# 16-bit high and low parts for the prefix of a linear attention, and another order of ScalarE's work

**Trace summary.** How to read it: one execution, slowest core, us unless ns; L and a number is a source line. 1 busy time by engine, 2 the same in 40 slices (tenths; PEclk the granted TensorE clock), 3 DMA queues, 4 the chain that set the end, 5 groups by cost and what they waited for, 6 DMA issues and landing times.

```text
span 392.1 us, 5640 instructions; the slowest of 8 cores (390.7 to 392.1 us)
## 1 busy us (share of the span) xinstructions
PE 382.8 (98%) x2070; PEld 311.7 (79%) x2070; DVE 292.4 (75%) x423; ACT 235.2 (60%) x413; POOL 75.1 (19%) x97
## 2 busy tenths in 40 slices
PE   8999999999999999999999999999999999999993
PEld 7888878888888888888888888889887888788652
DVE  3547994769889886889877688997789876665465
ACT  4579588787777688667668627353411566555300
POOL 1078922303414303044002000000001200000001
PEclk9999999999999999999999999999999999999998
DMA  8899633702766535053080741334000000000002
GB/s 206 278 251 320 232 79 105 234 14 61 209 180 194 162 71 198 2 129 102 38 250 18 219 158 55 107 106 110 0 0 2 3 3 0 2 0 2 2 27 80
DMA packets 12411, 41.25 MB, mean 105 GB/s; under 512 B 1376, under 2 KB 1632, under 8 KB 12256
## 3 DMA queue, kind: packets, MB, share of 16 engines
q1 hardware_dynamic: 12240, 40.83, 35.2%
q10 hardware_dynamic: 144, 0.07, 0.1%
HBM read 39.85 MB, written 1.05 MB: 104 GB/s over the span
## 4 chain that ended last, share of the span: by engine, by line
PE 79%; DVE 11%; issue 3%; ACT 3%; DMA 2%; POOL 1%; POOLq 0%; DVEq 0%; ACTq 0%
PE work L535 35%; PE state L535 20%; PE work L830 6%; PE state L830 5%; PE state L869 3%; PE work L555 3%; PE state L555 3%; PE work L869 2%; DMA stage_c<-w_ffn 1%; PE state L780 1%; DVE code_sum L1364 1%; DMA raw_first<-x_first 1%; DVE code_sum L1367 1%; DVE below L1347 1%; DVE codes L1349 1%
## 5 line engine op out<-in xcount | busy, mean ns | idle before, releaser
L535 PE MATMUL state<-kv_parts 128*128 128x512 f32 x336 | 83.6, 393 | 0.0
L535 PEld LDWEIGHTS state<-kv_parts 128*128 128x128 f32 x336 | 62.4, 188 | 12.7
L1266 DVE TENSOR_TENSOR kv_parts<-t,kv_parts 128x512 fp32r<-128x512 f32 x56 | 45.0, 809 | 22.6 <-ACT kv_parts L990 17.9
L983 ACT ACTIVATE t<-t,rest 128x512 f32<-128x512 f32 x33 | 23.8, 720 | 21.9 <-DVE t L1325 21.9
L535 PE MATMUL work<-w_t,x_odd 128*128 128x512 f32 x144 | 35.6, 389 | 0.0
L535 PE MATMUL work<-w_kv,x_even 128*128 128x512 f32 x138 | 33.5, 390 | 0.0
L535 PEld LDWEIGHTS work<-w_t,x_odd 128*128 128x128 f32 x144 | 27.0, 188 | 5.6
L535 PEld LDWEIGHTS work<-w_kv,x_even 128*128 128x128 f32 x138 | 25.8, 188 | 5.3
L535 PE MATMUL work<-w_t,x_even 128*128 128x512 f32 x120 | 29.6, 389 | 0.0
L990 ACT ACTIVATE kv_parts<-t 128x512 fp32r<-128x512 f32 x44 | 27.7, 630 | 1.1
L535 PE MATMUL work<-w_kv,x_odd 128*128 128x512 f32 x108 | 26.6, 391 | 0.0
(11 more groups left out here) (204 smaller groups left out, 792.8 us busy)
## 6 DMA issues: line engine op xcount, KB each, us to landing
rows<-x_rows SPq DMA_DIRECT2D x14, 512.0 KB, 6.9
x_raw<-x_pairs SPq DMA_DIRECT2D x12, 512.0 KB, 7.7
stage_r<-w_ffn SPq DMA_DIRECT2D x10, 512.0 KB, 7.5
stage_e<-w_ffn SPq DMA_DIRECT2D x8, 512.0 KB, 6.2
stage_s<-w_ffn SPq DMA_DIRECT2D x8, 512.0 KB, 6.2
stage_c<-w_ffn SPq DMA_DIRECT2D x8, 512.0 KB, 3.9
late<-w_late SPq DMA_DIRECT2D x6, 512.0 KB, 5.5
raw_vk<-w_vk SPq DMA_DIRECT2D x8, 256.0 KB, 6.8
```

The costliest lines, as they stand in the source:

```text
L535: mm = pe.matmul(dst, lhs(a), rhs(b), start=start and n == 0, stop=stop and n == 2, skip_group_check=True)
L983: act.activation(slot32(use), src, ACT.Silu, scale=rest[:, use[1]:use[1] + 1]).then_inc(quarter_silu, 1)
L1266: dve.tensor_tensor(parts_of(use, 1), slot32(use)[:, 0:cols], parts_of(use, 0).bitcast(F32), ALU.subtract).then_inc(lo_ready, 1)
```

**Timings so far.**

- time, median of 3 runs: 393.62 us (393.22 to 393.7)
- the profiled execution: 394.26 us, span of its slowest core 392.1 us
- granted TensorE clock: 0.994 to 0.998 on the eight cores
- TensorE busy: 382.8 us (98%)
- TensorE weight loads: 311.7 us (79%)
- VectorE busy: 292.4 us (75%)
- ScalarE busy: 235.2 us (60%)
- GpSimd busy: 75.1 us (19%)

**Task.**

```python
xn = rms_norm(x)
q, k, v = silu(xn @ Wq.T), silu(xn @ Wk.T), silu(xn @ Wv.T)
g = sigmoid(xn @ Wg.T)
# chunk by chunk of 64 tokens:
#   o = (q @ k.T * causal) @ v + q @ kv
#   kv = kv + k.T @ v
x = layernorm(x + (o * g) @ Wp.T)
wu, wg, wd = ternary_quant(W_up), ternary_quant(W_gate), ternary_quant(W_down)   # scale = mean(|W|)
out = layernorm(x + (silu(x @ wu.T) * (x @ wg.T)) @ wd.T)
```

**Change tried.** The parts of the prefix (x of pairs 1 to 11, their weights, T1 to T4, and k and v of all 28 chunks) become float16 instead of float32r. The weights and k, v are scaled by factors that are computed on the chip from the weights' sum of squares: statistics on VectorE, a small matmul that spreads the sum over the partitions, powers on GpSimd. The scales are taken back in `rest` and when the state is read. The high parts of the T blocks move from GpSimd to ScalarE, and 16-bit copies of three pairs of weight blocks are added (`high_pairs`, `low_pairs`). The copies of P1 and P6 and the sums of magnitudes change their places in ScalarE's list. The first four chunks, pair 0 and the own block keep float32r for their projections.

```diff
@@ buffers
-    (_, t_raw), (w_t,), ... [("w_t", [P, 2, 4, 2, D], F32R)],
+    (w_t, t_raw), ...       [("w_t", [P, 2, 4, 2, D], F16), ("t_raw", [P, 4, 2, D], F32)],
-        [("x_even", [P, 2, 7, HALF], F32R)],
+        [("x_even", [P, 2, 7, HALF], F16), ...],
+        [("x_plain", [P, 2, 4, HALF], F32R)],
-        [("kv_parts", [P, KV_SLOTS, 2, 2, D], F32R)])
+        [("w_pairs", [P, 2, 6, D], F16), ..., ("kv_parts", [P, KV_SLOTS, 2, 2, D], F16)])
@@ magnitudes
-SUMS = {0: [0, 1, 2, 16], 1: [3, 4, 17], 2: [5, 6, 7], 3: [18], 4: [8, 9], 5: [10, 11], 6: [14, 15, 19], 7: [12, 13], 8: [20],
+SUMS = {0: [0, 1], 1: [2, 16, 3, 4], 2: [5, 6, 7], 3: [17], 4: [8, 9], 5: [10, 11, 18], 6: [14, 15, 19], 7: [12, 13], 8: [20],
         9: [21], 10: [22], 11: [23]}
+def sums_at(q, place):
+    first = int(len(SUMS[q]) > 2)
+    return (SUMS[q][:first], SUMS[q][first:first + 1], SUMS[q][first + 1:])[place]
@@ sync
         sp.wait_ge(traw_ready, 4)
+        sp.wait_ge(wpairs_lo, 3)
@@ tensor
+            if (kind, c) == PLAIN[0]:
+                pe.wait_ge(total_ready, 1)
-            return lambda b, k: w_kv[:, K_, b, first + k, :]
+            return lambda b, k: w_pairs[:, b, first + k, :]
-            pe.wait_ge(tlo_ready, 2)
+            pe.wait_ge(tlo_ready, 1)
...
+            if k == KT - 1:
+                pe.wait_ge(w_squared, 1)
+                pe.wait_ge(bank_read, ORDER_ROWS["fv", 0])
+                pe.matmul(bank(("fv", 0))[:, 0:1], ones[:], w_square[:], start=True, stop=True,
+                          skip_group_check=True).then_inc(squares_spread, 1)
@@ scalar
+            if in_halves(use):
+                act.wait_ge(factors_ready, 2)
...
+            if in_halves(use):
+                act.activation(parts_of(use, 0), slot32(use), ACT.Copy, scale=factor(OF_KV)).then_inc(hi_ready, 1)
...
+        def high_pairs(n):
+            which, first = ((K_, 0), (K_, 2), (V_, 2))[n]
+            act.wait_ge(factors_ready, 1)
+            act.activation(w_pairs[:, 0, 2 * n:2 * n + 2, :], raw_vk[:, first:first + 2, which, :], ACT.Copy,
+                           scale=factor(OF_WEIGHTS)).then_inc(wpairs_hi, 1)
...
+            act.activation(w_t[:, 0, n], t_raw[:, n], ACT.Copy, scale=factor(OF_WEIGHTS)).then_inc(thi_ready, 1)
...
         function_of(PLAIN[1])
-        sum_piece(SUMS[0][0])
+        high_pairs(0)
+        high_pairs(1)
         function_of(PLAIN[2])
         square_x(2)
+        high_t(T2)
+        high_t(T3)
         split_x(1)
         function_of(PLAIN[3])
         split_combined(1)
-        for t in SUMS[0][1:]:
-            sum_piece(t)
+        high_pairs(2)
+        high_t(T1)
         for q in range(1, PAIRS):
...
             keep(q, "P1", of_p1_p5)
             if q > 1:
                 high_of(q - 1, K_B)
+            else:
+                high_t(T4)
+                for t in SUMS[0]:
+                    sum_piece(t)
+            for t in sums_at(q, 0):
+                sum_piece(t)
             silu_of(q, K_A)
             high_of(q, K_A)
+            if q == 1:
+                keep(q, "P6", of_p6)
             if q + 2 < PAIRS:
                 square_x(q + 2)
+            if q > 1:
+                keep(q, "P6", of_p6)
             if q + 1 < PAIRS:
                 split_x(q + 1)
-            keep(q, "P6", of_p6)
...
             keep(q, "P5", of_p1_p5)
-            for t in SUMS[q][:1]:
+            for t in sums_at(q, 1):
                 sum_piece(t)
             silu_of(q, V_B)
             high_of(q, V_B)
-            for t in SUMS[q][1:]:
-                sum_piece(t)
             silu_of(q, V_A)
             high_of(q, V_A)
+            for t in sums_at(q, 2):
+                sum_piece(t)
...
-            act.activation(kv[:, 0, t, :], state[t][:], ACT.Copy).then_inc(kvhi_ready, 1)
+            act.activation(kv[:, 0, t, :], state[t][:], ACT.Copy, scale=factor(STATE_BACK)).then_inc(kvhi_ready, 1)
@@ vector
+        def square_weights():
+            for k in range(KT):
+                for n in (V_, K_):
+                    dve.wait_ge(vk_loaded[k][n], 16)
+                    dve.bn_stats(w_stats[:, 2 * k + n, :], raw_vk[:, k, n, :]).then_inc(w_summed, 1)
...
...
             low_early(k)
+        square_weights()
         low_plain()
+        total_of_weights()
+        dve.wait_ge(factors_ready, 2)
...
-        for n in range(2):
-            low_t(n)
+        low_pairs(0)
+        low_pairs(1)
         scale_x(1)
         combine_x(1)
         low_part(PLAIN[2])
         low_x(1)
-        low_t(2)
+        low_t(T2)
+        low_t(T3)
         low_combined(1)
         low_part(PLAIN[3])
-        low_t(3)
+        low_pairs(2)
...
+            if q == 1:
+                low_t(T4)
@@ gpsimd
-            pool.tensor_tensor(rest[:, cols], rest[:, cols], rms[:, cols], ALU.mult).then_inc(rest_ready, 1)
+            pool.tensor_tensor(rest[:, cols], rest[:, cols], rms[:, cols], ALU.mult).then_inc(rest_made, 1)
+            pool.wait_ge(rest_made, q)
+            pool.tensor_scalar(rest[:, cols], rest[:, cols], factor(WEIGHTS_BACK), None, ALU.mult).then_inc(rest_ready, 1)
+        def make_factors():
+            pool.wait_ge(total_ready, 1)
+            pool.tensor_tensor(factor(ROOT), factor(TOTAL), minus_half[:, 0:1], ALU.pow).then_inc(root_ready, 1)
+            pool.wait_ge(root_ready, 1)
+            pool.tensor_scalar(factor(OF_WEIGHTS), factor(ROOT), WEIGHT_SCALE, None, ALU.mult).then_inc(factors_ready, 1)
+            pool.tensor_scalar(factor(OF_KV), factor(ROOT), KV_SCALE, None, ALU.mult).then_inc(factors_ready, 1)
...
-            for n in range(4):
-                pool.tensor_copy(w_t[:, 0, n], t_raw[:, n]).then_inc(thi_ready, 1)
```

More of the change, by code:

```diff
@@ L54 @@
 NORM_FLOOR = 1e-30
+WEIGHT_FLOOR = 1e-30
+WEIGHT_SCALE = 8192.0
+KV_SCALE = 2048.0
 QUANT_EPS = 1e-8
 V_, K_ = range(2)
+TOTAL, ROOT, OF_WEIGHTS, OF_KV, WEIGHTS_BACK, KV_BACK, STATE_BACK = range(7)
 UP, GATE = range(2)
@@ L94 @@
 T1, T2, T3, T4 = range(4)
+T_ORDER = (T2, T3, T1, T4)
 K_A, V_B, V_A, K_B = range(4)
@@ L258, in build @@
     stats2 = sb("stats2", [P, TT + 1, 6], F32)
+    w_stats = sb("w_stats", [P, 2 * KT, 6], F32)
+    w_mean = sb("w_mean", [P, 2], F32)
+    w_square = sb("w_square", [P, 1], F32)
+    factors = sb("factors", [P, 7], F32)
     ln2 = sb("ln2", [P, TT, 2], F32)
@@ L270, in build @@
         [("w_out", [P, 2, KT, D], F32R), ("code_sum", [P, 4, ET, HALF], F8)])
-    (_, t_raw), (w_t,), (w_q, w_g), (kv,), (hT,) = overlay(
-        [("w_t_high", [P, 4, 2, D], F32), ("t_raw", [P, 4, 2, D], F32)],
-        [("w_t", [P, 2, 4, 2, D], F32R)],
+    (w_t, t_raw), (w_q, w_g), (kv,), (hT,) = overlay(
+        [("w_t", [P, 2, 4, 2, D], F16), ("t_raw", [P, 4, 2, D], F32)],
         [("w_q", [P, 2, KT, D], F32R), ("w_g", [P, 2, KT, D], F32R)],
@@ L282, in build @@
         [("rows_own", [P, TT, D], F32)])
-    (_, even_raw), (x_even,), (y_sum,), (qT,) = overlay(
-        [("x_even_rest", [P, 10, HALF], F32), ("even_raw", [P, 4, HALF], F32)],
-        [("x_even", [P, 2, 7, HALF], F32R)],
+    (x_even, even_raw), (x_plain,), (y_sum,), (qT,) = overlay(
+        [("x_even", [P, 2, 7, HALF], F16), ("even_raw", [P, 4, HALF], F32)],
+        [("x_plain", [P, 2, 4, HALF], F32R)],
         [("y_sum", [P, 2, 4, 2, HALF], F16)],
@@ L292, in build @@
         [("ogT", [P, 2, KT, OWN], F32R)])
-    (x_early,), (_, odd_raw), (x_odd, stage_s), (_, stage_c), (gateT, sT) = overlay(
+    (x_early,), (x_odd, _, odd_raw, stage_s), (_, stage_c), (gateT, sT) = overlay(
         [("x_early", [P, 2, KT, FIRST * P], F32R)],
-        [("x_odd_rest", [P, 10, HALF], F32), ("odd_raw", [P, 4, HALF], F32)],
-        [("x_odd", [P, 2, 7, HALF], F32R), ("stage_s", [P, PIECE], F32)],
+        [("x_odd", [P, 2, 7, HALF], F16), ("x_odd_rest", [P, 3, HALF], F32), ("odd_raw", [P, 4, HALF], F32),
+         ("stage_s", [P, PIECE], F32)],
         [("gate_place", [P, KT, OWN], F32), ("stage_c", [P, 2, PIECE], F32)],
         [("gateT", [P, KT, OWN], F32), ("sT", [P, 2, (4 + 3 + 2 + 1) * P], F32R)])
-    (u32, y32, yT, silu_u, h32), (kT, v_own), (kv_parts,) = overlay(
+    (u32, y32, yT, silu_u, h32), (kT, v_own), (w_pairs, _, kv_parts) = overlay(
         [("u32", [P, TT, D], F32), ("y32", [P, TT, D], F32), ("yT", [P, 2, KT, OWN], F16), ("silu_u", [P, 2, OWN], F32),
@@ L370, in parts_of, with in_halves, factor @@
         return kv_parts[:, n % KV_SLOTS, kind in ("fv", "pv"), part, :]
+    def in_halves(use):
+        return use[0] in ("fk", "fv", "pk", "pv")
+    def factor(which):
+        return factors[:, which:which + 1]
     def score_parts(j, part):
@@ L374, in score_parts @@
         return sT[:, part, first:first + OWN - P * j]
+    w_summed, root_ready, back_ready, rest_made = (sem(n) for n in ("w_summed", "root_ready", "back_ready", "rest_made"))
+    w_squared, squares_spread, total_ready, factors_ready, wpairs_hi, wpairs_lo = (
+        sem(n) for n in ("w_squared", "squares_spread", "total_ready", "factors_ready", "wpairs_hi", "wpairs_lo"))
```

(120 more changed lines are left out.)

12 lines of the change are left out of this document (7 added, 5 removed).

**Effect.** Faster: a run takes 1.3% less time than it did.

The changed kernel takes 388.3 us where the one before takes 393.6 us: the ratio is 0.9865, with a 95% interval of 0.9845 to 0.9884, so about 5.3 us less (6.1 to 4.6). Timed again beside one of the experiments, the ratio was 0.9865 too (0.9846 to 0.9884). In some executions a few cores are held at a granted clock near 0.92, and the slowest core's time is then 411 us, which is also the plain median of the first timing; the ratios and rows here leave such executions out.

What follows compares the result with a forecast made beforehand. The prediction took TensorE, busy without a gap, to bound the prefix. It summed 393.6 - 8.6 (pace) + 0.3 (spreading matmul) + 2.2 (pair 1) + 0.9 (pair 2) = 388.4 us, range 385.4 to 391.4 us.

Steps and rivals of the forecast that it cites:

- The pace of 16-bit matmuls was read from the feed-forward part: Prefix on TensorE: twelve 16-bit matmuls were to take 2.59 us, as in the feed-forward part, instead of 2.72 us.
- All 798 matmuls give 10.8 ns each, 8.6 us: Prefix, state (28 chunks x 12) and products (11 pairs x 42): 8.6 us less, all of it on the path.
- The statistics of the weights are hidden, and the spreading matmul costs 0.3 us: Statistics were to fit VectorE's 6.54 us of idle time; the spreading matmul, with GpSimd's turn, to cost TensorE perhaps 0.3 us.
- ScalarE makes TensorE wait 2.2 us in pair 1 for the copy of P5: Pair 1: T4's high part and three sums, between ScalarE's copies of P1 and P5, make TensorE wait 2.2 us.
- Another 0.9 us in pair 2: Pair 2: TensorE was to wait another 0.9 us while ScalarE's delay from pair 1 is worked off.
- Later pairs do not wait: Pairs after pair 2: TensorE was expected to have no added wait.
- The way to the other side: Prefix: float16 matmuls keep float32r's pace, only added waits remain, about 396 us; chance of slower by over 0.2%: 0.06.

**Why the prediction was nearly exact in the time and not in its steps.**

The forecast was 388.4 us with a range of 385.4 to 391.4; about 388.3 us was measured. The main cause of the gain is the pace of the matmuls: twelve of 512 columns take 2.59 us with float16 parts and 2.72 us with float32r, 215.9 against 226.7 ns each, in a stretch where TensorE sets the time. With float16 for k and v alone, nothing else changed, the kernel took 391.63 us (ratio 0.9928); with the new order of ScalarE's work alone, in float32r, it took 394.4 us (ratio 1.0008).

**The pace of 16-bit matmuls was read from the feed-forward part.** Right: 2.59 us for twelve there, 2.59 us now in the prefix. The rows read were of fp8 codes streamed past float16 weights, so that two float16 operands would run at the same pace was an inference; it held. The Trainium skill's page "TensorE: Matmul & The Clock Gate", section "Back-to-back issue gap", has N / 2.4 + 2.5 ns at the full clock for the gap of a single matmul, 215.8 ns for 512 columns: by that rule float16 gets what it got here, and the float32r rows, at 226.7 ns and the same granted clock of 1.00, don't fit. The same page, section "Weight-path perf modes", has the fast weight load for 128 weights that are not FP32 at about twice the speed; the trace agrees, 98 ns for a float16 load and 188 for a float32r one. Whether it is the load or the moving operand that paces float32r was not tried.

**All 798 matmuls give 10.8 ns each, 8.6 us.** This term was too large. Only 5.1 us arrived in the spans (391.09 to 386.00, mean of the cores), and not all of the rest is waits. The nine pairs 3 to 11 gave 5.84 us of 6.42. At the end of the prefix nearly nothing came of 0.26 us: there float16 blocks stand between float32r blocks, and on core 4 the stretch that begins with the own block and holds both float16 blocks takes 17.24 us in both kernels (217.10 to 234.34 us before, 210.96 to 228.20 now). With float16 for k and v alone, where every float16 block has such neighbours, only 1.74 of 2.33 us came in pairs 3 to 11, without a wait of TensorE. That turns between the two types have a price is shown by this. Ahead of pair 1 the turns explain little: from the first matmul of pair 0 to pair 1, six of eight cores took 21.51 to 21.61 us where it had been 22.02, nearly the whole 0.52 us; the other two waited 0.46 and 0.67 us for a silu on ScalarE.

**The statistics of the weights are hidden, and the spreading matmul costs 0.3 us.** Right as far as can be seen: 4.84 us of statistics lie in VectorE's idle time. The first matmul of pair 0 starts 0.31 us later (27.57 to 27.88 us, means of eight cores). But the same point lies up to 1.1 us apart from core to core, so how much of this is the change's is open; on core 4 the spreading matmul itself takes 0.14 us of TensorE's time (24.70 to 24.84 us).

**ScalarE makes TensorE wait 2.2 us in pair 1 for the copy of P5.** This is the step that failed, in the place and in the size. The backlog is real, and ScalarE runs without idle time from the copy of P1 to that of P5; but TensorE is caught one copy earlier, at P6, where its next matmul starts 1.02 us late (core 4; 1.16 in the mean of the cores). I added up the new work between the copies of P1 and P5 and overlooked that nearly all of it, the high part of T4 and three sums, lies ahead of the copy of P6, while the squares and splits of x lie behind. Once TensorE has waited for P6, it arrives later at P5 and finds it nearly ready: P3, which adds into P5's bank, starts 0.13 us late. A wait that comes first spends the slack of the ones behind it. The two together are 1.15 us on core 4 and not 2.2. What was left out of the size stands in the trace of before (core 4, ScalarE, then TensorE):

```profile
54.81 0.73 ACT L983 ACTIVATE t<-t,rest 128x512 f32<-128x512 f32 x1 [0.82 <-DVE t L1325]
```

```profile
50.10 3.06 PE L535 MATMUL work<-w_kv,x_odd 128*128 128x512 f32 x12
62.74 1.52 PE L535 MATMUL work<-w_kv,x_odd 128*128 128x512 f32 x6
```

ScalarE had another 0.82 us of idle time between the two copies, and the copy of P1 started 3.31 us behind the start of the pair (50.10 to 53.41), because three sums stood ahead of it; in the changed kernel they stand behind it, and it starts at 2.51 us (49.23 to 51.74). The work between the two copies grew by 4.4 us. Taken off are the 1.31 us of idle time ahead of P5's copy, these 0.82 us, 1.24 us from the end of P5's copy to P3 at 62.74, and 0.80 us for the earlier copy of P1; added are 0.86 us, because TensorE without its waits would be at P3 that much sooner (11.78 us behind the start of the pair instead of 12.64). That leaves 1.1 us, and 1.15 us was measured. A part of the work is also of another size: the high part of T4 took 1.13 us and not 1.05, the high parts of k and v take 719 ns and not 630, because their scale is now a factor from memory. On that the Trainium skill's page "ScalarE: Activation LUTs", section "What ACT_TABLE_LOAD costs", says that each [128,1] pointer operand adds about 93 ns; the trace agrees with 89 ns.

**Another 0.9 us in pair 2.** Near: the copy of P6 is late there again, by 1.15 us. The late starts of pairs 1 and 2 together are 2.45 us in the mean of the cores, against the 3.1 forecast; by the times of the two pairs (31.27 us against 30.52 before, with 1.43 us less expected from the pace) it is 2.2 us. With the nine sums of those pairs cut to 16 of 1024 columns, the two pairs took 2.45 us less (386.27 us, ratio 0.9795), so the sums are the cause.

**Later pairs do not wait.** Nearly: 0.58 us in nine pairs, at the state's matmuls, for VectorE's low parts. It comes with the new order of the lists: with 16-bit parts and the old order of ScalarE's work these pairs took 129.95 us instead of 130.61, and with the new order in float32r 136.96 instead of 136.45.

So the costs were forecast at 3.4 us and came to 3.5 us, but in other places: 0.9 us less in pairs 1 and 2, and about 1.1 us more in parts of the pace that never arrived. That the sum hit so nearly is luck: the errors cancel. The way to the other side, float16 at float32r's pace, did not happen.

**What to carry to other kernels.**

When TensorE is busy without a gap, read its pace per matmul from the chain, for each data type that the kernel already uses; a difference of 5% in the pace, times the count, is the price or the gain of a change of type, and blocks of the new type between blocks of the old one give less. When work is moved in another engine's list, go through every hand-over in order, not only the last: the first late one takes the wait, and the ones behind it are then nearly in time. When a wait is cured by reordering, look further down the list for what comes back: here 0.7 of 1.8 us with the new order in all pairs, and 0.7 of 1.2 us with one more copy moved forward in pair 2.

**What the runs showed of the hardware.**

- Matmuls of 512 columns in float32r follow each other at 226.7 ns and in float16 at 215.9 ns, at the same granted clock of 1.00.
- Weight loads of 128 columns take 188 ns in float32r and 98 ns in float16.
- A float16 block of twelve and the float32r block behind it took 5.36 us together, where the two paces add up to 5.31 us; over 27 such turns the loss was 22 ns each on average.
- A copy on ScalarE of 512 columns with a scale read from memory took 719 ns, without one 630 ns; of 1024 columns 1.13 and 1.05 us.
